# A fused transformer layer on eight cores: wider softmax tiles, reordered FFN accumulation, shorter LayerNorm

## The edit

Four parts. (1) Attention: one exp now covers two key tiles (128x1024) and is issued after the second of them; PT has six slots, the score ring four banks; the copy of the finished product moves from ScalarE to VectorE. (2) FFN output: the loops are turned, so that one bank takes its 16 matmuls and is added into the residual before the next bank begins. (3) LayerNorm: the copy to bf16 before the multiply is gone, both halves' broadcasts are made ahead of the applies, two PSUM rows are reused, and copies and squares wait for less. (4) LayerNorm C is emitted while the projection's PSUM is still held, with a wait for each chunk, and the first FFN matmuls no longer wait for the whole of it.

```diff
         def emit_st(h, c):
...
-            bank_guard = (Texp[h][c - 3] if c >= 3 else
-                          (Texp[h - 1][13 + c] if h >= 1 else qev_last))
+            bank_guard = (Texp[h][c - 4] if c >= 4 else
+                          (Texp[h - 1][12 + c] if h >= 1 else qev_last))
...
-        def emit_exp(h, c):
-            ring_guard = (Tus[h][c - 4] if c >= 4 else
-                          (Tus[h - 1][12 + c] if h >= 1 else None))
-            Texp[h][c] = sc.op(
+        def emit_exp_pair(h, c0):
+            c1 = c0 + 1
+            ring_guard = (Tus[h][c1 - NPT] if c1 >= NPT else
+                          (Tus[h - 1][16 - NPT + c1] if h >= 1 else None))
+            tok = sc.op(
                 "scalar",
-                lambda e, c=c: e.activation(
-                    PT[:, (c % 4) * 512:(c % 4) * 512 + 512],
-                    ps_st[:, (c % 3) * 512:(c % 3) * 512 + 512],
+                lambda e, c0=c0: e.activation(
+                    PT[:, (c0 % NPT) * 512:(c0 % NPT) * 512 + 1024],
+                    ps_st[:, (c0 % 4) * 512:(c0 % 4) * 512 + 1024],
                     AF.Exp),
-                waits=[Tst[h][c], ring_guard],
+                waits=[Tst[h][c1], ring_guard],
                 inc="s_a")
+            Texp[h][c0] = Texp[h][c1] = tok
...
             T["avcopy"][h] = sc.op(
-                "scalar",
-                lambda e, av=av: e.activation(av, ps_u[:, :], AF.Copy),
-                waits=[Tus[h][15]], inc="s_a")
+                "vector",
+                lambda e, av=av: e.tensor_copy(av, ps_u[:, :]),
+                waits=[Tus[h][15]], inc="s_v")
...
                 emit_st(h, c)
                 if c == 4 and h >= 1:
                     emit_tail2(h - 1)
-                emit_exp(h, c)
+                if c % 2 == 1:
+                    emit_exp_pair(h, c - 1)
...
-                for j16 in range(16):
-                    nj = q * 16 + j16
-                    for o2 in range(2):
-                        for sub in range(2):
-                            bank = o2 * 2 + sub
+                for o2 in range(2):
+                    for sub in range(2):
+                        bank = o2 * 2 + sub
+                        for j16 in range(16):
+                            nj = q * 16 + j16
                             t_grp = sc.op(
                                 "tensor",
...
-                                inc="s_t" if (j16 == 15 and bank == 3) else None)
+                                inc="s_t" if j16 == 15 else None)
...
-                        t_cx = sc.op("vector",
-                                     lambda e, x=xseg, s=src_seg: e.tensor_copy(x, s),
-                                     waits=[guard], inc="s_v")
                         last_mul = sc.op("vector",
-                                         lambda e, t=tseg, x=xseg:
-                                         e.tensor_tensor(t, x, abc[:, 0:subw], ALU.mult),
-                                         waits=[t_ca, t_cx], inc="s_v")
+                                         lambda e, t=tseg, s=src_seg, lo=lo:
+                                         e.tensor_tensor(t, s, abc[:, lo:lo + subw],
+                                                         ALU.mult),
+                                         waits=[t_ca, t_cb, guard], inc="s_v")
...
-            src_ready_of=lambda dc: [t_res_load, kv_other_done])
+            src_ready_of=lambda dc: [t_res_load] + bank_toks_A,
+            mm_extra=kv_other_done)
...
-            src_ready_of=lambda dc: [res1_all])
...
+                src_ready_of=lambda dc: [res1_ev[dc]])
...
-                                   xh2 if (q == 0 and j16 < 2 and dc == 0)
+                                   t_caE if (q == 0 and j16 < 2 and dc == 0)
+                                   else None,
+                                   t_cbE if (q == 0 and j16 < 2 and dc == 0)
                                    else None],
```

More of the change, by code:

```diff
@@ L183, in build @@
         x2b = es.enter_context(nc.sbuf_tensor("x2b", [128, 1024], BF16))
-        abc = es.enter_context(nc.sbuf_tensor("abc", [128, 512], BF16))
-        bbc = es.enter_context(nc.sbuf_tensor("bbc", [128, 512], BF16))
-        tmp = es.enter_context(nc.sbuf_tensor("tmp", [128, 1024], F32))
+        abc = es.enter_context(nc.sbuf_tensor("abc", [128, 1024], BF16))
+        bbc = es.enter_context(nc.sbuf_tensor("bbc", [128, 1024], BF16))
+        tmp = (es.enter_context(nc.sbuf_tensor("tmp", [128, 512], F32))
+               if debug else None)
         tmp2 = es.enter_context(nc.sbuf_tensor("tmp2", [128, 1024], BF16))
@@ L201, in load_wblk_at, with emit_ln @@
                           waits=[wblk_free[slot]], stream="w")
-        def emit_ln(src_of, dst_off, width, tag, src_ready_of=None):
+        def emit_ln(src_of, dst_off, width, tag, src_ready_of=None,
+                    mm_extra=None):
             nsub = max(1, width // 512)
@@ L209, in emit_ln @@
                 sums2 = ps.enter_context(nc.psum_tensor("psB" + tag, [1, 1024], F32))
-                rowA = ps.enter_context(nc.psum_tensor("psC" + tag, [1, 1024], F32))
-                rowB = ps.enter_context(nc.psum_tensor("psD" + tag, [1, 1024], F32))
                 mm_toks = []
@@ L234, in emit_ln @@
                               e.matmul(d, onescb[:, :], r, start=st, stop=sp),
-                              waits=[t_cp] + tok_small_all)
+                              waits=[t_cp, mm_extra] + tok_small_all)
                         mm_toks.append(sc.op(
@@ L252, in emit_ln @@
                               lambda e: e.scalar_tensor_tensor(
-                                  rowA[0:1, 0:width], mean_sb[0:1, 0:width], -1.0,
+                                  sums[0:1, 0:width], mean_sb[0:1, 0:width], -1.0,
                                   mean_sb[0:1, 0:width], ALU.mult, ALU.mult),
@@ L257, in emit_ln @@
                               lambda e: e.tensor_tensor(
-                                  rowB[0:1, 0:width], scr_sb[0:1, 0:width],
-                                  rowA[0:1, 0:width], ALU.add),
+                                  sums2[0:1, 0:width], scr_sb[0:1, 0:width],
+                                  sums[0:1, 0:width], ALU.add),
                               waits=[t_ex2, t_nm2], inc="s_v")
                 t_lnv = sc.op("scalar",
-                              lambda e: e.activation(rowA[0:1, 0:width],
-                                                     rowB[0:1, 0:width], AF.Ln,
+                              lambda e: e.activation(sums[0:1, 0:width],
+                                                     sums2[0:1, 0:width], AF.Ln,
                                                      bias=EPS),
@@ L267, in emit_ln @@
                                lambda e: e.activation(scr_sb[0:1, 0:width],
-                                                      rowA[0:1, 0:width], AF.Exp,
+                                                      sums[0:1, 0:width], AF.Exp,
                                                       scale=NEGHALF),
@@ L282, in emit_ln @@
                 bcb = ps2.enter_context(nc.psum_tensor("psF" + tag, [128, 512], F32))
-                last_mul = None
-                last_add = None
                 for sub in range(nsub):
@@ L297, in emit_ln @@
                     t_ca = sc.op("vector",
-                                 lambda e: e.tensor_copy(abc[:, 0:subw], bca[:, 0:subw]),
-                                 waits=[t_ba, last_mul], inc="s_v")
+                                 lambda e, lo=lo: e.tensor_copy(
+                                     abc[:, lo:lo + subw], bca[:, 0:subw]),
+                                 waits=[t_ba], inc="s_v")
                     t_cb = sc.op("vector",
-                                 lambda e: e.tensor_copy(bbc[:, 0:subw], bcb[:, 0:subw]),
-                                 waits=[t_bb, last_add], inc="s_v")
+                                 lambda e, lo=lo: e.tensor_copy(
+                                     bbc[:, lo:lo + subw], bcb[:, 0:subw]),
+                                 waits=[t_bb], inc="s_v")
+                last_mul = None
+                for sub in range(nsub):
+                    lo = sub * subw
                     for dc in range(DCH):
                         seg = dc % 2
-                        xseg = xb[:, seg * 512:seg * 512 + subw]
                         tseg = tmp2[:, seg * 512:seg * 512 + subw]
@@ L309, in emit_ln @@
                         guard = adds[-2] if len(adds) >= 2 else None
-                        t_cx = sc.op("vector",
-                                     lambda e, x=xseg, s=src_seg: e.tensor_copy(x, s),
-                                     waits=[guard], inc="s_v")
                         last_mul = sc.op("vector",
-                                         lambda e, t=tseg, x=xseg:
-                                         e.tensor_tensor(t, x, abc[:, 0:subw], ALU.mult),
-                                         waits=[t_ca, t_cx], inc="s_v")
```

(54 more changed lines are left out.)

## What the kernel has to compute

```python
x = L0_attn_x                        # [4, 2048, 2048] f32
x = x + attn(layernorm(x), Wq, bq, Wk, bk, Wv, bv, Wo, bo)
x = x + ffn(layernorm(x), W0, bias0, W1, bias1)
# attn: 16 query heads of 128, 4 key/value heads,
#       softmax(Q K^T / sqrt(128)) V, then Wo
# ffn:  gelu(x W0^T + bias0) W1^T + bias1, with N = 8192
# layernorm: no scale, no shift, eps 1e-5
```

## Baseline

| what | figure |
|---|---|
| median of the runs | 2152.83 us |
| profiled execution: its own time, its span | 2154.77 us, 2153.0 us |
| TensorE busy, ScalarE busy, VectorE busy | 1864.1, 507.5, 412.2 us |
| reciprocal that ends each attention iteration: first and last of 32 start at | 446.6 and 971.0 us |
| exp 128x512 (L562): 512 of them, mean | 597 ns |
| FFN matmuls (L779, L817): busy, for 2,048 each | 444.0, 475.6 us |
| TensorE idle before L817, released by the residual adds L850 and L842 | 33.8 and 13.0 us |
| apply of LayerNorm C, on the chain of waits | 1135.3 to 1182 us; first copy 0.43, later ones mostly 0.35, multiply 0.44, add 0.42 us |
| granted clock, 1135 to 1182 us; attention, 430 to 978 us | 0.50; 1.00 |
| granted clock in four FFN output stretches of 16 to 18 us | 1.00, 1.00, 1.00, 0.91 |

### Its profile

The page is one execution under the profiler, slowest core; times in us unless marked ns, Lnnn a source line. Parts: engine busy times, 40 slices in busy tenths (PEclk is TensorE's granted clock), DMA queues, the critical chain, the costliest instruction groups (busy, mean ns, idle before and its releaser), DMA issues.

```text
span 2153.0 us, 19917 instructions; the slowest of 8 cores (2137.3 to 2153.0 us)
## 1 busy us (share of the span) xinstructions
PE 1864.1 (87%) x7464; PEld 715.7 (33%) x7464; DVE 412.2 (19%) x625; ACT 507.5 (24%) x843; POOL 120.1 (6%) x229
## 2 busy tenths in 40 slices
PE   3576589999999999997971998899999999999988
PEld 0131233422222222223420443344433443344433
DVE  3714600022222222221147001110011001100011
ACT  2214011155555555550040110001100110001000
POOL 0020221100000000000000000000000000000000
PEclk8797899999999999998995999999999999999999
DMA  9472478700000000003440343344433443344254
GB/s 244 118 98 41 55 122 133 130 1 0 1 0 0 1 0 1 0 1 69 79 79 0 69 77 54 65 74 74 78 59 59 88 79 65 63 71 77 59 118 117
DMA packets 40447, 135.56 MB, mean 63 GB/s; under 512 B 5411, under 2 KB 13604, under 8 KB 36132
## 3 DMA queue, kind: packets, MB, share of 16 engines
q0 software_dynamic: 32288, 109.07, 30.4%
q1 hardware_dynamic: 8068, 25.23, 3.6%
HBM read 234.95 MB, written 8.39 MB: 113 GB/s over the span
## 4 chain that ended last, share of the span: by engine, by line
PE 47%; DVE 6%; issue 1%; DMA 0%; ACT 0%; DVEq 0%; POOLq 0%; ACTq 0%
PE ps_f L817 21%; PE ps_f L779 21%; PE ps_o L684 5%; DVE RES L850 3%; DVE RES L842 1%; DVE tmp L315 1%; DVE XH L319 1%; DVE xb L311 1%; PE psAC L234 0%; PE psBC L240 0%; DMA wblk<-wo_h 0%; DVE xb L223 0%; DVEq L59 0%; PE psEC L288 0%; PE psFC L293 0%
## 5 line engine op out<-in xcount | busy, mean ns | idle before, releaser
L817 PE MATMUL ps_f<-Dact,w1st 128*128 128x512 bf16 x2048 | 475.6, 388 | 46.8 <-DVE RES L850 33.8
L779 PE MATMUL ps_f<-XH,w0st 128*128 128x512 bf16 x2048 | 444.0, 380 | 44.1 <-DVE XH L319 44.1
L562 ACT ACTIVATE PT<-ps_st 128x512 bf16<-128x512 f32 x512 | 302.1, 597 | 193.3 <-PE ps_st L552 193.3
L817 PEld LDWEIGHTS ps_f<-Dact,w1st 128*128 128x128 bf16 x2048 | 201.8, 99 | 319.9 <-issue 103.2
L779 PEld LDWEIGHTS ps_f<-XH,w0st 128*128 128x128 bf16 x2048 | 200.6, 98 | 288.0 <-issue 47.3
L795 ACT ACTIVATE Dact<-ps_f,b_sb 128x512 bf16<-128x512 f32 x128 | 81.0, 684 | 746.1 <-PE ps_f L779 746.1
L576 PE MATMUL ps_u<-PT,VB 128*128 128x512 bf16 x512 | 193.3, 377 | 34.9 <-ACT PT L562 34.9
L601 DVE RECIPROCAL recip<-ps_sums 1x512 f32<-1x512 f32 x32 | 107.1, 3346 | 529.9 <-PE ps_sums L584 529.9
L552 PE MATMUL ps_st<-QB,KB 128*128 128x512 bf16 x512 | 194.0, 389 | 0.9 <-ACT QB L516 0.9
L584 PE MATMUL ps_sums<-PT,onescb 128*1 128x512 bf16 x512 | 193.1, 377 | 0.0
L850 DVE TENSOR_TENSOR RES<-ps_f,RES 128x512 f32<-128x512 f32 x96 | 59.6, 683 | 658.9 <-PE ps_f L817 658.9
(11 more groups left out here) (85 smaller groups left out, 723.2 us busy)
## 6 DMA issues: line engine op xcount, KB each, us to landing
w0st<-w_h POOLq DMA_DIRECT2D x64, 512.0 KB, 5.2
w1st<-w1q POOLq DMA_DIRECT2D x32, 1024.0 KB, 8.1
wblk<-wq_h POOLq DMA_DIRECT2D x32, 512.0 KB, 6.3
wblk<-wk_h POOLq DMA_DIRECT2D x16, 512.0 KB, 8.1
wblk<-wo_h POOLq DMA_DIRECT2D x16, 512.0 KB, 6.3
outT<-RES SPq DMA_DIRECT2D x16, 512.0 KB, 9.5
XS<-xA SPq DMA_DIRECT2D x16, 256.0 KB, 4.7
XS<-xB SPq DMA_DIRECT2D x16, 256.0 KB, 4.1
```

The source lines that it names most:

```text
L562: lambda e, c=c: e.activation(PT[:, (c % 4) * 512:(c % 4) * 512 + 512], ps_st[:, (c % 3) * 512:(c % 3) * 512 + 512], AF.Exp),
L779: e.matmul(ps_f1[par * 2 + sub][:, :], w0st[:, slot * D + dc * 128:slot * D + (dc + 1) * 128], XH[:, dc * 1024 + sub * 512:dc * 1024 + sub ...
L817: e.matmul(ps_f2[bank][:, :], w1st[:, slot * 4096 + j16 * 256 + o2 * 128: slot * 4096 + j16 * 256 + o2 * 128 + 128], Dact[:, j16 * 1024 + ...
```

## On the chip

New time over old: 1.1476, so slower.

The changed kernel takes 2481.49 us (median of 11 runs) against 2155.86 us (median of 10 runs of before, together with those made later): a ratio of 1.1476, 95% interval 1.1437 to 1.1515. It is slower. Both medians include some disturbed runs of either kernel; the ratio is of undisturbed ones alone.

What follows compares the result with a forecast made beforehand. The prediction took attention to be bound by a loop between TensorE and ScalarE, left without cover by the change. It summed 2153 + 294 (attention) - 75 (FFN output) - 20 (LayerNorm, FFN start) = 2352 us, predicting 2350, range 2270 to 2500.

Steps and rivals of the forecast that it cites:

- The loop: Attention: TensorE and ScalarE wait for each other; 26.1 us per iteration against 16.92, about 294 us more over 32 iterations.
- a pair: Attention, two key tiles sharing one exp: score to exp, exp, way back and five matmul steps, 3.10 us.
- The estimate for the exp: Attention: the joint exp of 1,024 elements takes about 1.0 us, estimated from 0.98 for the 1x1024 activation.
- an uncovered broadcast: Attention: the broadcast of the reciprocal, now with no cover, adds about 1.3 us to each iteration's eight pairs.
- The sum, 2352 us: Whole kernel: 2153 us before, plus 294 for attention, less 75 for FFN output and 20 for LayerNorm and FFN start.
- The FFN output, forecast at 75 us less: FFN output: four 2.50 us adds per group fall behind the next bank's matmuls, winning about 2.3 of each, 32 times.
- LayerNorm and the earlier FFN start, forecast at 20 us less: LayerNorm saves a 0.35 us copy per chunk, partly lost to a slower multiply; with earlier FFN start, 20 us less.
- early copies and squares bring almost nothing: LayerNorm: copies and squares that wait for less gain almost nothing, as two buffers hold them back.
- The rival on the other side, 2058 us: Attention: score matmuls run ahead, keeping 16.9 us per iteration, kernel 2058 us; chance 0.03 for faster by over 2%.
- the other two terms, 95 us: FFN output, 75 us less, and LayerNorm with the earlier FFN start, 20 us less, without any loss in attention.

## Review

### Why the prediction was right, and what was sized too small

**The main cause of the outcome.** The change joins the exps of two key tiles and issues the joint exp after the second tile's score matmul, while TensorE's next instruction is still the product of the first tile, which needs that exp. TensorE and ScalarE then take turns. With the exp put back to one per tile, and all else of the change kept, the kernel took 2051.83 us, 0.952 of the kernel before, where the changed kernel took 2481.49, 1.1476 of it: the pairing costs about 421 us and the rest of the change gains 103. Of the 421, about 298 us are the turns themselves and about 123 the lower clock that TensorE was granted meanwhile.

**The loop.** The prediction built a pair from 0.49 us from score to exp, 1.0 for the exp, 0.14 back and five matmul steps, 3.10 us in all. The trace after shows 0.49, 1.02, 0.15 and 1.46, and 3.11 from exp to exp. Eight pairs and an uncovered broadcast were to make 26.1 us per iteration, and with the clock held at full by filler matmuls an iteration took 26.2. The estimate for the exp, made from another activation of 1,024 elements, was 0.02 us short. Two remarks of the prediction went too far, though the sum does not use them. It called attention in the kernel before bound by a loop and not by either engine's work; but there TensorE was busy 507 of the 548 us from 430 to 978, and its waits for the exp came to 34.9 us in all, so its own matmuls, at steps of 0.23 to 0.31 us, mainly set the pace. And it called TensorE idle half of attention after the change, where it stood 1.26 of 3.11 us. The Trainium skill, "ScalarE: Activation LUTs", "What ACT_TABLE_LOAD costs", has an activation take a fixed part plus 0.833 ns for each element along the free side; this case agrees with the slope: 597 ns for 512 and 1024 ns for 1,024 are 0.834 ns for each element more. The fixed part is all that a wide exp saves: two narrow ones are 1.19 us, one wide one is 1.02.

**The clock, the term that was mis-sized.** The sum, 2352 us, took every matmul at full clock, and named the lower clock only as something that lengthens the upper side, without a price. It is what came: attention ran at a mean granted clock of 0.77 on the slowest core, a pair at 1.2 GHz took 4.39 us instead of 3.11, and an iteration on average 30.6 us (448.9 to 1396.7 over 31). When four unread matmuls per pair were put into TensorE's wait, the clock stood at 1.00 and the kernel took 2352.36 us. By the ratios to the kernel before the clock is worth about 123 us, nearly the whole distance between the 2350 us that was forecast and the 2481.49 us that came; the result lies inside the range because its upper end had been left open for this. The Trainium skill, "TensorE: Matmul & The Clock Gate", "What's actually happening", puts the rule as "the default state is throttled, and activity releases the throttle"; the filled kernel agrees, with 1,024 more matmuls and the clock up from 0.77 to 1.00. The profile of before had a hint: in LayerNorm C's apply, with TensorE nearly idle, the granted clock was 0.50, and in one FFN output stretch (1826 to 1844 us), behind stops of 0.94 us and three times 0.22, it was 0.91.

**The FFN output, forecast at 75 us less.** The mechanism is right, but the size is near in part by luck. With one bank completed and added while the next is filled, 512 matmuls run in 110.51 us without a stop, and from the first output matmul to the last the time fell from 853.0 to 773.4 us, 79.6 less. The forecast counted 32 waits of about 2.3 us; only the 28 that lie inside a quarter were there, 7 of 2.49 and 21 of 2.25 us, about 65 us. The other 15 us or so are clock: after 9 of the 28 waits the next 61 matmuls took about 15.0 us instead of 13.34, and over the whole stretch the clock was 0.98 before and is 1.00 now. The sum had no such term, and the two errors nearly cancel.

**LayerNorm and the earlier FFN start, forecast at 20 us less.** 7.7 us less ahead of attention and 16.9 around LayerNorm C, 24.6 in all, read from the two traces. Of the 16.9, about 10 are LayerNorm C's apply, 36.6 us where it was 46.7, and about 8 the first FFN matmuls that now run inside it; about 1 was lost ahead of the apply. The multiply from f32 did get slower, 0.44 to 0.69 us, against the 0.35 us copy and its gap that went away: a round of 1.13 instead of about 1.39 us. That early copies and squares bring almost nothing was not tested by itself; the projection's stage changed by 0.9 us.

**The rival on the other side, 2058 us,** supposed that scores run ahead so that attention keeps its 16.9 us per iteration. The timeline refutes it: TensorE stands 1.26 us before the first product of the pair, and the next score matmul comes after that product. It is what happens once the pairing is removed: an iteration then took 17.04 us and the kernel 2051.83, so the other two terms, 95 us, were together near the 103 us measured.

### What to carry to other kernels

When two engines hand tiles to each other, write out the order of the waiting engine's instructions and count what stands between the last input of a joined operation and its first consumer. Joining the exps of two tiles here made the exp longer, 1.02 us instead of 0.60, and at the same time left no matmul of another tile to run beneath it. The consumer then has to lag by a whole joined group more: with the products four tiles behind instead of two, the very same wide exp gave 1.69 us per pair instead of 3.11, though the broadcast of the reciprocal then came up too early and added 43.8 us of waits. Price idle TensorE time twice: once as the wait, here about 298 us, and once as the lower clock for the matmuls after it, here about 123.

### What the runs showed of the hardware that was not expected

With one wait of about 1.26 us for the exp in every pair of tiles, none longer than 1.5 us, the granted clock was down in long stretches: 0.57 to 0.97 over 50 us windows on the slowest core, and differently on each core. The cores of one run took 2414.2 to 2478.9 us where those of the filled kernel lie between 2330.5 and 2346.6 us. Adding work that nobody reads made the kernel about 123 us faster. And in the kernel with the products four tiles behind, two stops of 0.94 and 1.28 us with a single group of three matmuls between them were followed by matmuls at the lower clock, in windows of 4 us at 0.86 and 0.71.
